# Three banks for the maxima in the gate's tail, stores awaited one stage later, an early table load, and experts' rows turned by VectorE

**Profiler page.** One profiled execution on the slowest core, in us unless ns is written; L12 is line 12 of the kernel. 1 busy time (PEld: TensorE's weight loads), 2 busy tenths in 40 slices (PEclk: granted clock), 3 DMA queues, 4 the chain that ended last, 5 costly groups with the idle time before them and its releaser, 6 DMA issues. The chain is left out here.

```text
span 1762.7 us, 31939 instructions
## 1 busy us (share of the span) xinstructions
PE 1544.0 (88%) x10066; PEld 842.8 (48%) x10066; DVE 1221.7 (69%) x2347; ACT 1013.8 (58%) x1733; POOL 189.9 (11%) x366
## 2 busy tenths in 40 slices
PE   5028999987997799999999999999998866999997
PEld 5025655655554222323323232323222756999997
DVE  4879999954676688888888888888983661222222
ACT  3169999943543477777777777777777542222221
POOL 0021111121110000000000000000000361222222
PEclk9569999997999899999999999999999978999999
DMA  3030101012894222222222122222211557555551
GB/s 101 0 84 13 41 19 47 13 49 78 265 266 153 81 67 67 58 55 59 67 67 65 45 56 67 66 67 54 55 38 43 173 207 256 192 198 198 199 198 60
DMA packets 159147, 171.28 MB, mean 97 GB/s; under 512 B 73102, under 2 KB 119183, under 8 KB 158992
## 3 DMA queue, kind: packets, MB, share of 16 engines
q1 hardware_dynamic: 153008, 155.54, 29.6%
q0 software_dynamic: 4432, 12.66, 1.8%
q10 hardware_dynamic: 1552, 1.30, 0.2%
HBM read 120.73 MB, written 49.23 MB: 96 GB/s over the span
## 5 line engine op out<-in xcount | busy, mean ns | idle before, releaser
L1374 DVE TENSOR_REDUCE at_mx<-at_pmx 128x1 f32<-128x512 f32 x980 | 620.0, 680 | 66.0 <-PE at_pmx L1440 64.9
L1361 ACT ACTIVATE at_p<-at_pst 128x512 f32<-128x512 f32 x1024 | 539.3, 601 | 218.4 <-PE at_pst L1459 207.1
L1440 PE MATMUL at_pmx<-at_k,at_q 96*128 96x512 bf16 x980 | 375.7, 384 | 0.9 <-DVE at_mx L1374 0.6
L1459 PE MATMUL at_pst<-at_q,at_k 99*128 99x512 bf16 x1024 | 352.8, 382 | 17.1 <-ACT at_p L1361 12.8
L1469 PE MATMUL at_pacc<-at_p,at_v 128*32 128x512 f32 x2048 | 272.8, 604 | 0.9 <-ACT at_p L1361 0.7
L1440 PEld LDWEIGHTS at_pmx<-at_k,at_q 96*128 96x128 bf16 x980 | 95.2, 97 | 237.2 <-DVE at_mx L1374 175.0
L539 ACT ACTIVATE ws_A<-ws_steps,par_beta,par_alpha 128x672 f32<-128x672 bf16 (+2 forms) x256 | 200.2, 855 | 4.8 <-issue 4.3
L629 DVE TENSOR_TENSOR ws_AT<-ws_pA,ws_hitT 128x768 f32<-128x768 f32 (+1 forms) x192 | 180.1, 949 | 17.0 <-PE ws_pA L688 16.4
L1459 PEld LDWEIGHTS at_pst<-at_q,at_k 99*128 99x128 bf16 x1024 | 99.4, 98 | 164.5 <-ACT at_p L1361 100.2
L688 PE MATMUL ws_pA<-ident,ws_A 128*128 128x128 f32 x1088 | 147.5, 281 | 25.8 <-ACT ws_A L539 24.4
L1979 ACT ACTIVATE ex_hT<-ex_pH 128x1024 f32<-128x1024 f32 x39 | 39.9, 1024 | 212.5 <-PE ex_pH L2020 212.5
(11 more groups left out here) (237 smaller groups left out, 1470.0 us busy)
## 6 DMA issues: line engine op xcount, KB each, us to landing
ex_w<-in_L_ffn_w SPq DMA_DIRECT2D x39, 1024.0 KB, 5.1
at_q<-scratch_qs SPq DMA_DIRECT2D x192, 64.0 KB, 2.7
at_k<-scratch_ks SPq DMA_DIRECT2D x192, 64.0 KB, 2.8
ex_row<-scratch_routed SPq DMA_DIRECT2D x39, 258.0 KB, 4.9
scratch_v<-gp_v SPq DMA_DIRECT2D x8, 1024.0 KB, 7.8
at_v<-scratch_v SPq DMA_DIRECT2D x32, 256.0 KB, 3.3
w<-in_L_ffn_w SPq DMA_DIRECT2D x16, 512.0 KB, 4.3
scratch_qs<-gp_split SPq DMA_DIRECT2D x16, 384.0 KB, 3.3
```

What stands on the lines that cost most here:

```text
L1361: a.activation(pt[k // 2 % 4][:, k % 2, :], pst[bank(k)][:], ACT.Exp).then_inc(exped, 1)
L1374: v.reduce_max(mx[u % 2][:, m // 2, m % 2:m % 2 + 1], pmx[bank(m)][:], AX.X).then_inc(red, 1)
L1440: nc.tensor.matmul(pmx[bank(m)][:], qst[u][0:ROWS, h, nt * P:(nt + 1) * P], kst[u][0:ROWS, h, kh * HALF:(kh + 1) * HALF], start=True, stop ...
L1459: nc.tensor.matmul(pst[bank(k)][:], kst[u][:, h, t * P:(t + 1) * P], qst[u][:, h, p * HALF:(p + 1) * HALF], start=True, stop=True).then_in ...
```

**Starting point.**

| | us |
|---|---|
| time, median of 3 runs (lowest to highest) | 1761.52 (1757.77 to 1762.68) |
| the profiled execution's own time | 1764.4 |
| its span in the profile | 1762.7 |
| TensorE matmuls busy (PE) | 1544.0 (88%) |
| VectorE busy (DVE) | 1221.7 (69%) |
| ScalarE busy (ACT) | 1013.8 (58%) |

**Task.**

```python
def _L0_ffn_ref(x, ...):                     # B, N, D = 4, 1024, 256; 16 heads of 16; 8 experts, hidden 1024
    x = x + _msa(_layernorm(x, ln1_w, ln1_b), w_qkv, w_proj)     # softmax(q k^T / 4) v, then w_proj
    x = x + _moe_mlp(_layernorm(x, ln2_w, ln2_b), gate_w, gate_b, w1, w2)
    return x
# _moe_mlp: each token goes to the expert with the largest x @ gate_w + gate_b:
#   out = gelu(x @ w1[e]) @ w2[e]
x = _layernorm(x + _L0_attn_ref(x, ...))
x = _layernorm(x + _L0_ffn_ref(x, ...))
```

**Patch.** Four edits:

- In the gate's tail the maxima of unit 1 go to three PSUM banks in turn (the old one and the two of `pO`, idle by then). Two are issued ahead of the last chunk's projections, one behind each of the first four groups, three behind each of the last two; the wait for the reduction is for the maximum three before.
- The waits for all stores of the gate move from the end of its SyncE program into attention's, behind the loads of units 2 and 3. Unit 2's load moves from the gate's chunk 5 to attention's start (`AHEAD` from 3 to 2).
- ScalarE runs one tiny exp as the last instruction of the gate.
- In the experts, VectorE transposes the rows of every tile but the first, in 32 x 32 blocks from SBUF to SBUF, sixteen instructions a tile, up to four tiles ahead; ScalarE reads them from SBUF. TensorE transposes tile 0 alone. Rows are loaded one tile earlier.

```diff
@@ gate_and_project
+    LATE = [pM[:], pO[:, 0:2, :].rearrange("p t c -> p (t c)"), pO[:, 2:4, :].rearrange("p t c -> p (t c)")]
-    AHEAD = 3
+    AHEAD = 2
@@ sync
-            sp.wait_ge(y_out, 16 * CHUNKS)
-            sp.wait_ge(v_out, 16 * CHUNKS)
-            for q in range(4):
-                sp.wait_ge(s_out[q], 16 * CHUNKS)
@@ scalar
+            nc.scalar.activation(warm[:], hb2[:, 0:1], ACT.Exp)
@@ vector
-                v.reduce_max(att.mx[w][:, m // 2, m % 2:m % 2 + 1], pM[:], AX.X).then_inc(att.red, 1)
+                v.reduce_max(att.mx[w][:, m // 2, m % 2:m % 2 + 1], LATE[n % 3] if w else pM[:], AX.X).then_inc(att.red, 1)
...
+            peak(att.MAXIMA)
+            peak(att.MAXIMA + 1)
             for q in range(4):
                 remain(CHUNKS - 1, q)
                 if q:
                     low(CHUNKS - 1, q - 1)
-                for n in range(2):
-                    peak(att.MAXIMA + 2 * q + n)
+                peak(att.MAXIMA + 2 + q)
             low(CHUNKS - 1, 3)
-            for n in range(8, att.EARLY):
+            for n in range(6, att.EARLY):
                 peak(att.MAXIMA + n)
@@ tensor
                 if w:
-                    pe.wait_ge(att.split, 2)
-                if n:
+                    pe.wait_ge(silu3, CHUNKS)
+                    if n % 3 == 0:
+                        pe.wait_ge(att.split, 2)
+                    if m >= 3:
+                        pe.wait_ge(att.red, n - 2)
+                elif n:
                     pe.wait_ge(att.red, n)
-                nc.tensor.matmul(pM[:], att.qst[w][0:att.ROWS, h, nt * P:(nt + 1) * P],
+                nc.tensor.matmul(LATE[n % 3] if w else pM[:], att.qst[w][0:att.ROWS, h, nt * P:(nt + 1) * P],
...
+            peak(att.MAXIMA)
+            peak(att.MAXIMA + 1)
+            n = att.MAXIMA + 2
             for q in range(PARTS):
                 parts(CHUNKS - 1, q)
-                for n in range(2):
-                    peak(att.MAXIMA + 2 * q + n)
+                for _ in range(1 if q < 4 else 3):
+                    peak(n)
+                    n += 1
@@ attention, sync
+            load(0, 2)
             load(0, 3)
             for dst, src in later:
                 sp.dma_start(dst, src).then_inc(later_in, 16)
+            for done in [att.y0_out, att.v_out] + att.split_out:
+                sp.wait_ge(done, 16 * CHUNKS)
             units(sp, unit)
@@ experts, sync
             load_row(2)
+            load_row(3)
             load_w1(2)
             for j in range(3, MT):
-                load_row(j)
+                if j + 1 < MT:
+                    load_row(j + 1)
                 load_w1(j)
@@ experts, scalar
-                    a.activation(zT[:, k, :], pZ[:, k, :], ACT.Identity, ...)
+                    a.activation(zT[:, k, :], zr[j % 2][:, k, :] if j else pZ[:, k, :], ACT.Identity, ...)
@@ experts, vector
+            def turn(j):
+                dve.wait_ge(row_in[j % ROWS], j // ROWS * 16 + 16)
+                if j >= 3:
+                    dve.wait_ge(zd, (j - 1) * KC)
+                z = row[j % ROWS][:, 0:C].rearrange("p (k c) -> p k c", k=KC)
+                for q in range(P // Q):
+                    for c in range(P // Q):
+                        last = v.transpose(zr[j % 2][c * Q:(c + 1) * Q, :, q * Q:(q + 1) * Q], z[q * Q:(q + 1) * Q, :, c * Q:(c + 1) * Q])
+                last.then_inc(turned, 1)
+
+            TURNS = 4
+            for j in range(1, TURNS):
+                turn(j)
...
+                if j + TURNS < MT:
+                    turn(j + TURNS)
@@ experts, tensor
-            turn(0)
+            turn_first()
             for j in range(MT):
                 widen(j)
-                if j + 1 < MT:
-                    turn(j + 1)
                 if j:
                     narrow(j - 1)
```

More of the change, by code:

```diff
@@ L768, in attention_buffers @@
     a.v_in = [sem(f"at_v_in{i}") for i in range(a.RING)]
+    a.y0_out, a.v_out, a.split_out = sem("gp_y_out"), sem("gp_v_out"), [sem(f"gp_split_out{i}") for i in range(4)]
     a.one_rows, a.red, a.mxmm, a.topped, a.topT, a.split, a.rows_in = (sem("at_" + n) for n in (
@@ L808, in gate_and_project @@
     eps, power = sb("gp_eps", [P, T]), sb("gp_power", [P, T])
-    seen = sb("gp_seen", [P, 1])
+    seen, warm = sb("gp_seen", [P, 1]), sb("gp_warm", [P, 1])
     ve, rs, vn, rs2 = (sb("gp_" + n, [P, T]) for n in ("ve", "rs", "vn", "rs2"))
@@ L824, in gate_and_project @@
     part, hi, left, midd, lo, vd = (sem("gp_" + n) for n in ("part", "hi", "rest", "mid", "lo", "v"))
-    y_out, v_out, waited = sem("gp_y_out"), sem("gp_v_out"), sem("gp_waited")
-    s_out = [sem(f"gp_split_out{i}") for i in range(4)]
+    waited = sem("gp_waited")
+    y_out, v_out, s_out = att.y0_out, att.v_out, att.split_out
     INV = 6
@@ L1232, in attention @@
     HALF = L // 2
+    CHUNKS = TOKENS // HALF
     PV0 = 2
@@ L1909, in experts @@
     eps, power, ve, rs = (sb("ex_" + n, [P, 1]) for n in ("eps", "power", "ve", "rs"))
-    zT = sb("ex_zT", [P, KC, P])
+    zr, zT = [sb(f"ex_zr{i}", [P, KC, P]) for i in range(2)], sb("ex_zT", [P, KC, P])
+    Q = 32
     hT = [sb(f"ex_hT{i}", [P, HC, P]) for i in range(2)]
@@ L1913, in experts @@
     turned, zd, up, gelu, down, added = (sem("ex_" + n) for n in ("turned", "zT", "up", "gelu", "down", "added"))
-    consts, stats, waited, aggred, inv, outd = (sem("ex_" + n) for n in ("consts", "stats", "waited", "aggr", "rstd", "out"))
+    first_turned, consts, stats, waited, aggred, inv, outd = (sem("ex_" + n) for n in ("first_turned", "consts", "stats", "waited", "aggr", "rstd", "out"))
     sent = [sem(f"ex_sent{i}") for i in range(2)]
@@ L1967, in norm @@
             def norm(j):
-                a.wait_ge(turned, j + 1)
                 if j:
+                    a.wait_ge(turned, j)
                     a.wait_ge(up, j)
+                else:
+                    a.wait_ge(first_turned, 1)
                 for k in range(KC):
-                    a.activation(zT[:, k, :], pZ[:, k, :], ACT.Identity, bias=ln_b[:, k:k + 1], scale=ln_w[:, k:k + 1]).then_inc(zd, 1)
+                    a.activation(zT[:, k, :], zr[j % 2][:, k, :] if j else pZ[:, k, :], ACT.Identity, bias=ln_b[:, k:k + 1], scale=ln_w[:, k:k + 1]).then_inc(zd, 1)
             norm(0)
@@ L2001, in _, with turn_first @@
                 v.tensor_scalar(xo[j % OUTS][:], x[:], mv[:, 0:1], rs[:], ALU.subtract, ALU.mult).then_inc(outd, 1)
+                if j + TURNS < MT:
+                    turn(j + TURNS)
         @block.tensor
         def _(pe):
[L2005 to L2008, removed]
+            def turn_first():
+                pe.wait_ge(row_in[0], 16)
                 for k in range(KC):
-                    last = nc.tensor.transpose(pZ[:, k, :], row[j % ROWS][:, k * P:(k + 1) * P], ident[:])
-                last.then_inc(turned, 1)
+                    last = nc.tensor.transpose(pZ[:, k, :], row[0][:, k * P:(k + 1) * P], ident[:])
+                last.then_inc(first_turned, 1)
             def widen(j):
```

**Predicted.** TensorE was taken to bound both changed places, the gate's tail and the experts. Gains of 17 + 1 + 8 = 26 us, less 2, took 24 us off 1761.5: 1737.5 us, range 1730 to 1747 in 8 of 10 cases.

**Effect.** New time over old: 0.9844, so faster.

| | before | after |
|---|---|---|
| time, median (lowest to highest), us | 1761.08 (1757.77 to 1762.68, 4 runs) | 1732.28 (1730.80 to 1737.37, 4 runs) |
| span of the profiled execution, us | 1762.7 | 1730.5 |

The ratio is 0.9844, with a 95% interval of 0.9819 to 0.9869: 27.5 us less by the ratio (23 to 32 by the interval), 28.8 us between the medians.

What follows compares the result with a forecast made beforehand.

Steps and rivals of the forecast that it cites:

- The end of the tail: Gate's tail: with three banks the waits go, so attention should start near 577 us instead of 593.84, about 17 us less.
- The sum from the durations of six projection groups and twelve maxima: Gate's tail: six projections of 1.98 us and twelve maxima of 0.38 us need at most 16.4 us of TensorE.
- the 29 us that the stretch took before: Gate's tail before: time from the last chunk's first projection at 559.62 us to the last store's issue at 588.75.
- the 576 that were forecast: Gate's tail: estimated time in us near which the stage's work should end, VectorE's and ScalarE's splits overlapping TensorE.
- The landing of the last store: Gate's end: about 5 us before attention's first score; afterwards awaited by SyncE alone, behind attention's first loads.
- The early exp table: Gate's end: running the exp early was to save about 1 us more, beyond attention's earlier start.
- The experts: Experts' tiles: two TensorE transposes, 0.22 us in each of 38 tiles, go away, saving 8 us.
- VectorE's price: Experts: sixteen transposes cost VectorE under 4.5 us a tile, probably 2 to 3, fitting its 4.66 us of idle.
- The rival: Experts: at 0.4 us per block turn VectorE sets about 9 us a tile, total about 1808 us; slower given 0.05.
- The deduction of 2 us: Taken off the 26 us of gains for waits among the splits and for unit 2's later loads.
- the 24 us that were forecast: Whole kernel: total gain forecast off 1761.5 us, from 17 + 1 + 8 = 26 us less 2 us.

**Why the prediction was right.**

**The main cause.** The kernel became faster because TensorE no longer waits in the gate's tail for VectorE to empty the one PSUM bank of the maxima. A maximum issued at 565.64 us was reduced only from 567.68, since VectorE's program had the split of the group just projected in front of the reduction, and the split waited for ScalarE. Six of the twelve maxima waited for such a reduction before, 11.0 us in all, and over this stop-and-go the granted clock was 0.83, so that three groups of projections took 3.40, 3.47 and 3.09 us instead of 1.88 or 1.89: 4.3 us more. With the whole change the tail, from GpSimd's first step on the last chunk's layer norm (its variance) to attention's first score, fell from 47.3 to 28.8 us, which is 18.5 of the kernel's 28.8 us. With the three banks but the old order of maxima it was 29.5 us, with the new order but one bank 36.5 us: the banks carry the gain, and with them the order adds 0.7 us, most of which is ScalarE's early table load ending last in that run. With one bank the new order takes off some 6 to 8 us, an estimate (45.4 and 47.3 us of tail in two traces without it, less the 3.0 us that the later wait for the stores is worth), so it removes part of the same waits.

**The end of the tail, predicted at 577 us for attention's start.** It was 574.9. The sum from the durations of six projection groups and twelve maxima at full clock (16.4 us at most) held, because it priced the new state directly and not the waits that go. The fall of the clock, which the prediction does not name, was in the account through the 29 us that the stretch took before. All twelve maxima and six groups ran from 558.49 to 572.81, 14.3 us; the rows of 0.38 us for one maximum hold time in which the next matmul already runs (two in a row start 0.22 us apart), so the sum was high by about 2 us. TensorE was done 3.2 us ahead of the 576 that were forecast, but VectorE's last reduction ended 1.5 us behind TensorE (574.29), for which the sum had nothing. That the start came within 2.1 us is thus partly luck: two errors in size cancel in part.

**The landing of the last store, predicted to leave the path.** Shown: from VectorE's last reduction to the first score passed 3.55 us before (590.29 to 593.84) and 0.62 us after (574.29 to 574.91), and with the wait put back alone 3.58 us, 3.0 us of tail. Waits of 11.0, low clock of 4.3 and these 2.9 (3.55 less 0.62) make 18.2 of the 18.5 us of the tail; what is left over are small differences of either sign.

**The early exp table, predicted at 1 us.** The load moved beside VectorE's last reductions, and the first exp followed the first score after 0.41 us instead of 1.17 before and 1.17 with the exp taken out again: 0.76 us. In three other runs with the early load, where the first two scores took 1.01 us instead of 0.59, it followed after 0.62, so the gain there is 0.55 us. In after the load has no room to spare: the exp ends at 574.28 us, the last reduction at 574.29. That it shortens attention is not shown, since first to last score varied between 766.6 and 769.9 us over eight traces, and traces with an early and with a late load overlap.

**The experts, predicted at 8 us.** The traces show 7.24 to 7.02 us per tile and 296.2 to 288.4 us from first widen to the end: 7.8 us, as forecast. The edit alone moved the time by 6.0 us between the medians (2.3 to 9.0 by the interval). The term that was off in size is VectorE's price. Sixteen transposes of 64 elements a partition were put at 2 to 3 us, below 4.5; they took 3.97 us, 0.25 us each, nearly as much as an operation of 256 elements in the gate (1.13 us for four). So in these rows the price went by the number of instructions far more than by that of elements. The Trainium skill, "VectorE: DVE Perf Modes", section "The TRN2 errata — SBUF-src ops pay a fixed extra latency per instruction", gives (N + 151) / 0.96 ns for a float32 addition of N elements, most of it fixed when N is small. The trace agrees with it for the sum of 256 elements, which has one operand in PSUM (424 ns in the profile, 424 by the formula); carried over to a transpose of 64 elements, of which the section does not speak, it would give an estimate of 224 ns, and one transpose took 236. The rival, that VectorE sets the pace at 0.4 us a transpose, did not come true, but of 4.66 us of rest 0.56 are left.

**The deduction of 2 us was not needed.** It was set against waits among the splits and the later load of unit 2 of attention. The splits ran beside the projections, and attention from first to last score was no longer than before (767.6 against 768.9 us). The later load was not tried alone.

**The rest of the 28.8 us.** The predicted gains stand in the trace at 18.9 and 7.8, together 26.7 us; the remainder of the 32.2 us between the two spans lies in stages whose code is unchanged but for attention's first loads and the wait for the stores, 4.2 us of it between attention's last score and the experts' first widen. That stretch took 103.8 us in before, 99.6 in after, and 97.4 to 101.5 in six other runs, with either form of the gate and of the experts, so it is put down to spread, as far as single traces can show. With only the gate's edits the time fell by 22.7 us (17 to 29 by the interval), with only the experts' by 6.0. So of the 24 us that were forecast the parts for the tail and the experts are borne out; the 1 us for the table is not shown, and the 2 us of deduction had nothing to pay for.

**What to carry to other kernels.**

Where one engine fills a PSUM bank and another empties it behind other work of its own, price the wait at the queue in front of the reader (here up to 2.5 us for a reduction of 0.69 us), and give the writer idle banks before reordering. An engine that rests can take over work at a far worse unit price (3.97 us of VectorE for 0.22 us of TensorE a tile) as long as its rest is longer than the work; count instructions rather than elements when working out whether it fits. Price a new schedule from its full-clock state too, since ending the pauses can give the clock back (here 4.3 us). An instruction moved into a stage's end to hide it can become the last thing there: the early table load ended with the last reduction in this kernel, and, in the run with three banks and the old order, 0.6 us after it, when the last group of projections came 0.75 us later.

**What was not expected of the hardware.**

The same code of the experts' first tiles ran at different granted clocks in different runs. Tile 1's widen took 3.81 us in before and in after, and 5.44 us with the experts' edit alone and in two other runs with that edit; with the edit, the stage from first widen to the end took 288.3 or 288.4 us in the traces with the short one and about 291 in those with the long one. All three long ones are among the six traces with the experts' edit; the two traces without it show none, too few to tell whether the edit has a part in it. With it TensorE, which no longer transposes there, stood idle 1.92 us ahead of tile 1's widen, without it 1.64. The stretch of the first three tiles or so (length, busy time of the engines, granted clock as PEclk, DMA), first after, then the edit alone:

```profile
core 0: us, PE busy (x) PEld busy (x) DVE busy (x) ACT busy (x) POOL busy (x), PEclk, DMA share, GB/s
1442.10:1465.00 22.90, 20.98 (x140) 20.00 (x141) 17.37 (x73) 6.50 (x10) 1.81 (x3) 0.92 0.78 284
```

```profile
1466.00:1490.00 24.00, 22.03 (x128) 21.10 (x129) 16.25 (x68) 6.56 (x10) 1.81 (x3) 0.82 0.67 245
```

A granted clock of 0.92 against 0.82: TensorE had waited 15.5 us for the first row in after and 16.4 us in the other, and before, with 16.6 us, had 0.93 and 3.81 us; what decides between the two is not in the traces.
